# A second PSUM bank for the normalising broadcasts of four attention layers

## The chip, the cores and the metric

The kernel runs on the 8 cores of one Trainium2 chip. Each core computes one of the 8 sequences of the batch on its own, with all the weights, in one launch. The metric is the device time in microseconds of the slowest core.

## The reference, cut to what matters

Two layers, each with two attentions and two feed-forward blocks; every block is `x = x + f(layernorm(x))`, on x of 8 x 2048 x 1024 in float32. The change concerns the end of the four attentions. In all of them a head's output is a softmax over the keys applied to the values:

```python
attn = jax.nn.softmax(scores, axis=-1)
out = jnp.einsum('bhqk,bhkd->bhqd', attn, v)
...
return out @ Wout
```

The first has 8 heads of 128, causal, with a bias of rank one; the second 16 heads of 64, causal, with one null key per head; the third 16 heads of 64, causal. The fourth has 16 heads of 64 and three softmaxes per head (within windows of 128, over every fourth position, over all), whose mean is projected: `o = (o_loc + o_dil + o_glb) * (1.0 / 3.0)`. The feed-forward blocks are mixtures of experts and are not touched.

## The kernel before, in words

A core keeps x and the normalised x transposed in SBUF, 1024 channels by T = 2048 positions. The program is written as five lists of instructions, one per engine: `P.op(engine, fn, inc, waits)` appends an instruction to an engine's list with the semaphores it waits for, and `P.wait(engine, token)` appends a wait alone. The engines are "t" (TensorE, PE), "v" (VectorE, DVE), "s" (ScalarE, ACT), "g" (GpSimd, POOL, which issues most of the DMAs) and "y" (SyncE, SP). Each list is run strictly in order; each wait is an instruction of its own in it (`realize`, L125).

An attention first computes heads without dividing: for 512 queries at a time, TensorE makes scores, ScalarE their exponentials, and TensorE sums exponentials times values into PSUM. The sums of the exponentials, one row of 2048 per head, come out beside and are written to DRAM. When the heads are done, `RowBounce.recip_all` loads all the rows spread over 128 partitions, takes the reciprocals on ScalarE and writes them back to DRAM. Then comes the loop that the change edits, once for each head (in the fourth attention, for each head and softmax):

- `load_row` has POOL load the head's row of reciprocals into one of two row buffers. A load waits until the last matmul that read that buffer is done (`set_guard`).
- For each of four stretches of 512 positions (`s4`), one matmul with a column of ones (1 x 128) broadcasts the row to all partitions into a PSUM bank, and VectorE multiplies the head's output with that bank in place.
- After each stretch TensorE waits for the multiplication, so that the next broadcast may overwrite the bank.

The four loops are these. In `emit_attn_a` (aa): 8 heads, 32 steps, bank `qk_ps[0]`, matmul L609, multiplication L613; the output projection (L642) follows, whose weights POOL loads behind the last row. In `emit_attn_b` (ab): four groups of four heads, 16 steps per group, bank `nb_ps`, L1371 and L1375; the group's part of the output projection follows (L1390, banks `ab_yo0` and `nb_ps`), then the next group's projections (L1195). POOL's list has, behind the group's four row loads, the next group's weights (56 DMAs, then 16 for `ab_wo`), a memset and 8 small DMAs of the null keys (`ab_knull`); the next group's first matmul waits for all of them. In `emit_l1_attn_a` (ma): 16 heads, 64 steps, `nb_ps`, L1612 and L1616, then the projection L1640. In `emit_l1_attn_b` (mb): eight passes of two heads and three softmaxes, 24 steps per pass, `nb_ps`, L2312 and L2316; a second VectorE operation then copies or adds the product into `o_acc` (L2321, L2325 or L2330, by softmax), and TensorE waits for that one:

```python
                    P.wait("t", comb_last)
                bounce.set_guard(rb, bmm)
```

A pass ends with its part of the projection, one matmul (L2343) and one VectorE operation (L2350, L2354) per step, on the banks `mb_yo0` and `nb_ps` in turn.

Of the kernel before, what the change touches and what calls it, by code (L numbers as in the profile page):

```python
# [379 lines left out]
def emit_attn_a(P, ctx, C, xT, xnT, W):  # L380
# [17 lines left out]
    for h in range(H):  # L398
        P.dma("g", dirv[0:3, 2 * h:2 * h + 1], hd_sb[h:h + 1, 0:3],
              waits=[t2, mz] if h == 0 else [], sem="dv")  # L400
        P.dma("g", dirv[0:3, 2 * h + 1:2 * h + 2], hds_sb[h:h + 1, 0:3],
              waits=[sc] if h == 0 else [], sem="dv")
# [15 lines left out]
    qk_ps = [psb("aa_qkps%d" % i, [128, 512]) for i in range(2)]  # L418
# [26 lines left out]
    oev_by_head = {}  # L445
# [15 lines left out]
    for h in range(H):  # L461
# [49 lines left out]
        for which, src_t, dst, col in ((0, QTs[buf], qp_row, 2 * h),  # L511
                                       (1, KTs[buf], kp_row, 2 * h + 1)):
            for s4 in range(4):
                w = [qk_ev[(which, s4)]]
                if row_last is not None:
# [4 lines left out]
                    inc="st", waits=w)  # L520
# [8 lines left out]
        for qc in range(4):  # L529
# [17 lines left out]
            for kt in range(nkt):  # L547
# [7 lines left out]
                if last_exp[par] is not None:  # L555
# [4 lines left out]
                    waits=swaits)  # L560
# [3 lines left out]
                    inc="st")  # L564
# [6 lines left out]
                if kt >= 4 * qc:  # L571
# [4 lines left out]
                        waits=[etok])  # L576
# [4 lines left out]
            while pend:  # L581
# [4 lines left out]
                inc="sv", waits=[pvt])  # L586
# [15 lines left out]
    bounce.recip_all()  # L602
    P.wait("t", P.tok("sv"))
    norm_last = None
    for h in range(H):
        rap, rtok, rb = bounce.load_row(h)
        bmm = None
        for s4 in range(4):
            bmm = P.op("t", lambda e, s4=s4, rap=rap: e.matmul(  # L609
                qk_ps[0][:, 0:512], C["ones_row_b"][:],  # L610
                rap[0:1, s4 * 512:(s4 + 1) * 512], start=True, stop=True),
                inc="st", waits=[rtok, oev_by_head[h][s4]] if s4 == 0 else [])
            norm_last = P.op("v", lambda e, h=h, s4=s4: e.tensor_mul(  # L613
                O_all[:, h * T + s4 * 512: h * T + (s4 + 1) * 512],
                O_all[:, h * T + s4 * 512: h * T + (s4 + 1) * 512],
                qk_ps[0][:, 0:512]), inc="sv", waits=[bmm, oev_by_head[h][s4]])
            P.wait("t", norm_last)
        bounce.set_guard(rb, bmm)
    def load_wout(c, wbuf, guard):
        tk = None  # L620
# [10 lines left out]
    for c in range(NCH):  # L631
# [4 lines left out]
        for s4 in range(4):  # L636
# [4 lines left out]
            for hh in range(H):  # L641
# [5 lines left out]
                    waits=mmw if hh == 0 else [],  # L647
                    inc="st" if hh == H - 1 else None)
# [3 lines left out]
                inc="sv", waits=[mmtok])  # L652
# [421 lines left out]
def emit_attn_b(P, ctx, C, xT, xnT, W):  # L1074
# [62 lines left out]
    for g in range(4):  # L1137
# [224 lines left out]
            sums_guard = bounce[g].write(sums_sb[64:65, :], j, waits=[sev])  # L1362
        bounce[g].recip_all()
        norm_last = None
        for j in range(4):
            p, hh = j // 2, j % 2
            qbase = hh * 64
            rap, rtok, rb = bounce[g].load_row(j)
            bmm = None
            for s4 in range(4):  # L1370
                bmm = P.op("t", lambda e, s4=s4, rap=rap: e.matmul(  # L1371
                    nb_ps[:, 0:512], C["ones_row_b"][:],
                    rap[0:1, s4 * 512:(s4 + 1) * 512], start=True, stop=True),
                    inc="st", waits=[rtok] if s4 == 0 else [])
                norm_last = P.op("v", lambda e, p=p, qbase=qbase, s4=s4: e.tensor_mul(  # L1375
                    Oc[qbase:qbase + 64, p * T + s4 * 512: p * T + (s4 + 1) * 512],
                    Oc[qbase:qbase + 64, p * T + s4 * 512: p * T + (s4 + 1) * 512],
                    nb_ps[0:64, 0:512]), inc="sv", waits=[bmm])
                P.wait("t", norm_last)
            bounce[g].set_guard(rb, bmm)  # L1380
        mm = None
        ydone = None
# [25 lines left out]
def emit_l1_attn_a(P, ctx, C, xT, xnT, W):  # L1408
# [194 lines left out]
        prev_pe_done = pvsum_tok  # L1603
    bounce.recip_all()
    norm_last = None
    for h in range(H):
        hp, j = h // 2, h % 2
        qbase = j * 64
        rap, rtok, rb = bounce.load_row(h)
        bmm = None  # L1610
        for s4 in range(4):
            bmm = P.op("t", lambda e, s4=s4, rap=rap: e.matmul(  # L1612
                nb_ps[:, 0:512], C["ones_row_b"][:],
                rap[0:1, s4 * 512:(s4 + 1) * 512], start=True, stop=True),
                inc="st", waits=[rtok] if s4 == 0 else [])
            norm_last = P.op("v", lambda e, hp=hp, qbase=qbase, s4=s4: e.tensor_mul(  # L1616
                O_all[qbase:qbase + 64, hp * T + s4 * 512: hp * T + (s4 + 1) * 512],
                O_all[qbase:qbase + 64, hp * T + s4 * 512: hp * T + (s4 + 1) * 512],
                nb_ps[0:64, 0:512]), inc="sv", waits=[bmm, oev_by_head[h][s4]])
            P.wait("t", norm_last)  # L1620
        bounce.set_guard(rb, bmm)
    def load_wo(c, wbuf, guard):
        tk = None
# [360 lines left out]
def emit_l1_attn_b(P, ctx, C, xT, xnT, W):  # L1984
# [42 lines left out]
    for hp in range(8):  # L2027
# [275 lines left out]
            sums_guard = bounce.write(sums_sb[64:65, :], 3 * j + 2, waits=[sev])  # L2303
        bounce.recip_all()
        comb_last = None
        for j in range(2):
            qb = j * 64
            for pat, Osrc in ((0, Olo), (1, Odi), (2, Ogl)):
                rap, rtok, rb = bounce.load_row(3 * j + pat)
                bmm = None  # L2310
                for s4 in range(4):
                    bmm = P.op("t", lambda e, s4=s4, rap=rap: e.matmul(  # L2312
                        nb_ps[:, 0:512], C["ones_row_b"][:],
                        rap[0:1, s4 * 512:(s4 + 1) * 512], start=True, stop=True),
                        inc="st", waits=[rtok] if s4 == 0 else [])
                    t1 = P.op("v", lambda e, qb=qb, s4=s4, Osrc=Osrc: e.tensor_mul(  # L2316
                        otmp[qb:qb + 64, :], Osrc[qb:qb + 64, s4 * 512:(s4 + 1) * 512],
                        nb_ps[qb:qb + 64, 0:512]), inc="sv",
                        waits=[bmm] + ([comb_last] if comb_last is not None else []))
                    if pat == 0:  # L2320
                        comb_last = P.op("v", lambda e, qb=qb, s4=s4: e.tensor_copy(  # L2321
                            o_acc[qb:qb + 64, s4 * 512:(s4 + 1) * 512],
# [221 lines left out]
```

How the kernel before makes its waits and increments, by code:

```python
            def run(engine):  # L122
                for item in self.q[eng_name]:
                    if item[0] == "w":
                        engine.wait_ge(handles[item[1]], item[2])
                    else:
                        _, fn, inc, inc_k = item
                        ins = fn(engine)
                        if inc is not None:
                            ins.then_inc(handles[inc], inc_k)
```

## Time and profile before

| | us |
|---|---|
| median of three runs | 12466.97 |
| lowest and highest of them | 12447.5, 12495.32 |
| the profiled execution: time | 12522.6 |
| the profiled execution: span of its slowest core | 12521.0 |
| TensorE busy | 8919.9 (71%) |
| VectorE busy | 3360.4 (27%) |
| ScalarE busy | 3151.8 (25%) |

The shares are of the span. The profile shows the slowest core, core 5, and its times run from the span's start. PE is TensorE's matmuls and PEld its weight loads, which overlap them. A granted clock of 0.50 is 1.2 GHz, 1.00 is 2.4 GHz.

### The profile page before, as it was taken

The numbers are of one execution on the slowest core, as the hardware profiler recorded it, in microseconds if no ns is written. First come the engines' busy times: TensorE is split into PE (matmuls) and PEld (weight loads), VectorE is DVE, ScalarE is ACT, GpSimd is POOL, SyncE is SP. The second block draws the span as 40 slices with busy tenths as digits, with TensorE's granted clock in tenths as the row PEclk, the third lists the DMA queues.
The fourth block names the chain that finished last, engine by engine and source line by source line (L and its number), as shares of the span: only waits on it lengthen the run. The fifth ranks groups of instructions, "written<-read, shape, count | busy, mean of one in ns | idle before, by whom it ended". The sixth has DMA issues, their size and how long they took to land.

```text
span 12521.0 us, 99890 instructions; the slowest of 8 cores (12454.4 to 12521.0 us)
## 1 busy us (share of the span) xinstructions
PE 8919.9 (71%) x28458; PEld 2880.3 (23%) x28458; DVE 3360.4 (27%) x7099; ACT 3151.8 (25%) x5072; POOL 1175.1 (9%) x2125
## 2 busy tenths in 40 slices
PE   5897567875777754878688845876777777774677
PEld 1222222332122112323211112332121122221232
DVE  2111323323222333332322232112222222224211
ACT  2222100000443220000144511213333444432121
POOL 1100001021101100011100010110000000000111
PEclk6555678887556656878855576876555555555787
DMA  1000011121101101111100001110000000000112
GB/s 37 8 6 2 6 28 31 21 24 17 9 7 13 14 1 28 21 29 19 16 1 1 1 8 17 22 22 4 4 4 4 2 4 4 4 5 2 19 22 45
DMA packets 340359, 166.06 MB, mean 13 GB/s; under 512 B 249824, under 2 KB 324224, under 8 KB 337664
## 3 DMA queue, kind: packets, MB, share of 16 engines
q0 software_dynamic: 323712, 129.14, 9.0%
q1 hardware_dynamic: 12040, 22.14, 0.5%
q10 hardware_dynamic: 4096, 8.40, 0.4%
q8 instruction: 268, 4.39, 0.1%
q14 instruction: 243, 1.99, 0.1%
HBM read 269.93 MB, written 10.22 MB: 22 GB/s over the span
## 4 chain that ended last, share of the span: by engine, by line
PE 66%; DVE 15%; issue 7%; POOL 4%; ACT 4%; DMA 3%; DVEq 1%; ACTq 0%; SPq 0%; POOLq 0%
PE mb_pv L2264 4%; PE mb_sc L2245 4%; PE f_hps L1929 4%; PE f_hps_u L1929 4%; PE ab_pv L1294 3%; PE ma_sc L1565 3%; PE ab_sc L1320 3%; PE ma_pv L1547 2%; PE f_gps_u L922 2%; PE f_ups_u L930 2%; PE f_gps L922 2%; PE f_yps_u L952 2%; PE f_yps L952 2%; PE f_ups L930 2%; PE ln_sums_u L242 2%
## 5 line engine op out<-in xcount | busy, mean ns | idle before, releaser
L2253 ACT ACTIVATE mb_exp<-mb_sc,bias 128x512 bf16<-128x512 f32 x1024 | 701.0, 688 | 402.9 <-PE mb_sc L2245 399.4
L1328 ACT ACTIVATE ab_exp<-ab_sc,bias 128x512 bf16<-128x512 f32 x704 | 470.4, 687 | 891.5 <-PE ab_sc L1320 864.3
L2264 PE MATMUL mb_pv<-mb_exp,mb_vp 128*65 128x512 bf16 x992 | 627.9, 633 | 31.1 <-ACT mb_sums L2275 25.0
L2245 PE MATMUL mb_sc<-mb_qt,mb_kt 64*128 64x512 bf16 x1024 | 612.4, 604 | 0.0
L1573 ACT ACTIVATE ma_exp<-ma_sc,bias 128x512 bf16<-128x512 f32 x640 | 426.2, 687 | 469.1 <-PE ma_sc L1565 467.7
L1929 PE MATMUL f_hps<-xnT,f_wie 128*128 128x512 bf16 x2048 | 488.3, 404 | 46.8 <-DVE xT L1969 32.4
L1929 PE MATMUL f_hps_u<-xnT,f_wie_u 128*128 128x512 bf16 x2048 | 482.8, 401 | 46.6 <-DVE xT L1969 32.4
L1294 PE MATMUL ab_pv<-ab_exp,ab_vg 128*65 128x512 bf16 x704 | 432.2, 628 | 50.9 <-DVE ab_exp L1332 27.1
L1547 PE MATMUL ma_pv<-ma_exp,ma_vp 128*65 128x512 bf16 x640 | 391.0, 627 | 54.8 <-DVE ma_exp L1578 43.2
L1320 PE MATMUL ab_sc<-ab_qc,ab_kc 64*128 64x512 bf16 x640 | 361.4, 605 | 87.8 <-DVE ab_oc L1350 67.0
L1565 PE MATMUL ma_sc<-ma_qp,ma_kp 64*128 64x512 bf16 x640 | 362.1, 606 | 70.3 <-DVE ma_oall L1589 64.7
L2312 PE MATMUL mb_nb<-mb_b_r,ones_row_b 1*128 1x512 bf16 x192 | 111.3, 579 | 406.7 <-DVE mb_oacc L2330 155.7
L242 PE MATMUL ln_sums_u<-xT,ones_col_f 128*1 128x512 f32 x448 | 249.9, 641 | 187.4 <-DVE xnT L303 158.4
L2164 ACT ACTIVATE mb_exp<-mb_sc,bias 128x128 bf16<-128x128 f32 x256 | 90.6, 367 | 1076.2 <-PE mb_sc L2156 1070.7
L232 ACT ACTIVATE ln_xsq_u<-xT 128x1024 bf16<-128x1024 f32 x112 | 116.6, 1053 | 919.5 <-PE ln_sq_u L247 281.4
L568 ACT ACTIVATE aa_exp<-aa_scps,bias 128x512 bf16<-128x512 f32 x320 | 219.7, 687 | 399.4 <-PE aa_scps L561 399.4
L1916 ACT ACTIVATE f_h<-f_hps 128x512 bf16<-128x512 f32 x256 | 152.8, 597 | 594.5 <-PE f_hps L1929 594.5
L1916 ACT ACTIVATE f_h_u<-f_hps_u 128x512 bf16<-128x512 f32 x256 | 153.0, 598 | 584.4 <-PE f_hps_u L1929 584.4
L900 ACT ACTIVATE f_sgu_u<-f_gps_u 128x512 bf16<-128x512 f32 x128 | 76.4, 597 | 854.8 <-PE f_gps_u L922 854.8
L922 PE MATMUL f_gps_u<-xnT,f_wg_u 128*128 128x512 bf16 x1024 | 289.1, 434 | 0.0
L900 ACT ACTIVATE f_sgu<-f_gps 128x512 bf16<-128x512 f32 x128 | 76.4, 597 | 830.0 <-PE f_gps L922 830.0
L1929 PEld LDWEIGHTS f_hps<-xnT,f_wie 128*128 128x128 bf16 x2048 | 209.4, 103 | 325.5 <-issue 121.3
(535 smaller groups left out, 13194.5 us busy)
## 6 DMA issues: line engine op xcount, KB each, us to landing
f_wie<-L_ffn_input_experts POOLq DMA_DIRECT2D x128, 128.0 KB, 4.2
f_wie_u<-L_ffn_input_experts POOLq DMA_DIRECT2D x128, 128.0 KB, 4.1
xT<-xin SPq DMA_DIRECT2D x8, 1024.0 KB, 17.1
f_wg<-L_ffn_w_gate POOLq DMA_DIRECT2D x64, 128.0 KB, 8.4
f_wu<-L_ffn_w_up POOLq DMA_DIRECT2D x64, 128.0 KB, 8.5
f_wd<-L_ffn_w_down POOLq DMA_DIRECT2D x32, 256.0 KB, 6.3
f_wg_u<-L_ffn_w_gate POOLq DMA_DIRECT2D x64, 128.0 KB, 7.6
f_wu_u<-L_ffn_w_up POOLq DMA_DIRECT2D x64, 128.0 KB, 7.8
```

Source lines behind the costliest of these rows:

```text
L242: P.op("t", lambda e, c=c, lo=lo, h=h: e.matmul(sums_ps[h][:, 0:512], C["ones_col_f"][:], xT[:, c * T + lo + h * 512: c * T + lo + (h + 1) ...
L922: gmm = P.op("t", lambda e, c=c, ic=ic, s4=s4, buf=buf, gb=gb: e.matmul(g_ps[gb][:, 0:512], wg_sb[buf][:, c * 512 + ic * 128: c * 512 + (i ...
L930: umm = P.op("t", lambda e, c=c, ic=ic, s4=s4, buf=buf, gb=gb: e.matmul(u_ps[gb][:, 0:512], wu_sb[buf][:, c * 512 + ic * 128: c * 512 + (i ...
L952: mm = P.op("t", lambda e, c=c, s4=s4, ic=ic, buf=buf, yb=yb: e.matmul(y_ps[yb][:, 0:512], wd_sb[buf][:, ic * 1024 + c * 128: ic * 1024 + ...
L1294: tk = P.op("t", lambda e, j=j, vt_idx=vt_idx, kt=kt, nkt=nkt: e.matmul(pv_ps[:, 0:512], Vg[:, j * 1105 + vt_idx * 65: j * 1105 + (vt_idx ...
L1320: smm = P.op("t", lambda e, p=p, qbase=qbase, kt=kt, qc=qc, scp=scp: e.matmul(scp[:, 0:512], Kc[qbase:qbase + 64, p * T + kt * 128: p * T ...
L1547: tk = P.op("t", lambda e, j=j, kt=kt, nkt=nkt, buf=buf: e.matmul(pv_ps[:, 0:512], Vp[buf][:, j * 1040 + kt * 65: j * 1040 + (kt + 1) * 65 ...
L1565: smm = P.op("t", lambda e, buf=buf, qbase=qbase, kt=kt, qc=qc, scp=scp: e.matmul(scp[:, 0:512], Kp[buf][qbase:qbase + 64, kt * 128:(kt + ...
L1929: mm = P.op("t", lambda e, c=c, ic=ic, s4=s4, buf=buf, hb=hb: e.matmul(h_ps[hb][:, 0:512], wie[buf][:, c * 512 + ic * 128: c * 512 + (ic + ...
L2245: smm = P.op("t", lambda e, qb=qb, kt=kt, qc=qc, scp=scp: e.matmul(scp[:, 0:512], KT[qb:qb + 64, kt * 128:(kt + 1) * 128], QT[qb:qb + 64, ...
L2253: etok = P.op("s", lambda e, par=par, scp=scp: e.activation(out=expT[par][:, 0:512], in_=scp[:, 0:512], func=AF.Exp, scale=scale, bias=sh_ ...
L2264: tk = P.op("t", lambda e, j=j, kt2=kt2, qq2=qq2: e.matmul(pv_ps[:, 0:512], Vp[:, j * 1040 + kt2 * 65: j * 1040 + (kt2 + 1) * 65], expT[qq ...
```

## The change

Each of the four loops gets a second PSUM bank and uses the two in turn: `qk_ps[0]` and `qk_ps[1]` in the first, `nb_ps` and `yo_ps[0]` in the others. A broadcast matmul waits, after the row and whatever else it waited for, for the multiplication that last read its bank (`nb_guard`), that is, the one two steps earlier; the first two steps of a loop, a group or a pass have no such wait. In the first three loops the wait of TensorE for the multiplication of the same step is removed. In the fourth the line `P.wait("t", comb_last)`, which is not in the diff, stays. The number of matmuls and multiplications, their shapes and the DMAs are unchanged.

The diff is cut: the second loop is shown by its banks, its guard and its end, since its body is the third's with other names.

```diff
--- before.py
+++ after.py
@@ -602,19 +602,24 @@
     bounce.recip_all()
     P.wait("t", P.tok("sv"))
     norm_last = None
+    nb_guard = {}
     for h in range(H):
         rap, rtok, rb = bounce.load_row(h)
         bmm = None
         for s4 in range(4):
-            bmm = P.op("t", lambda e, s4=s4, rap=rap: e.matmul(
-                qk_ps[0][:, 0:512], C["ones_row_b"][:],
+            nb = (h * 4 + s4) % 2
+            w = [rtok, oev_by_head[h][s4]] if s4 == 0 else []
+            if nb_guard.get(nb) is not None:
+                w.append(nb_guard[nb])
+            bmm = P.op("t", lambda e, s4=s4, rap=rap, nb=nb: e.matmul(
+                qk_ps[nb][:, 0:512], C["ones_row_b"][:],
                 rap[0:1, s4 * 512:(s4 + 1) * 512], start=True, stop=True),
-                inc="st", waits=[rtok, oev_by_head[h][s4]] if s4 == 0 else [])
-            norm_last = P.op("v", lambda e, h=h, s4=s4: e.tensor_mul(
+                inc="st", waits=w)
+            norm_last = P.op("v", lambda e, h=h, s4=s4, nb=nb: e.tensor_mul(
                 O_all[:, h * T + s4 * 512: h * T + (s4 + 1) * 512],
                 O_all[:, h * T + s4 * 512: h * T + (s4 + 1) * 512],
-                qk_ps[0][:, 0:512]), inc="sv", waits=[bmm, oev_by_head[h][s4]])
-            P.wait("t", norm_last)
+                qk_ps[nb][:, 0:512]), inc="sv", waits=[bmm, oev_by_head[h][s4]])
+            nb_guard[nb] = norm_last
         bounce.set_guard(rb, bmm)
     def load_wout(c, wbuf, guard):
         tk = None
@@ -1362,21 +1367,27 @@
...
+        nbank2 = [nb_ps, yo_ps[0]]
+        nb_guard = {}
...
+                nb = (j * 4 + s4) % 2
+                w = [rtok] if s4 == 0 else []
+                if nb_guard.get(nb) is not None:
+                    w.append(nb_guard[nb])
...
+                    nbank2[nb][:, 0:512], C["ones_row_b"][:],
...
-                P.wait("t", norm_last)
...
+                nb_guard[nb] = norm_last
@@ -1603,21 +1614,27 @@
         prev_pe_done = pvsum_tok
     bounce.recip_all()
     norm_last = None
+    nbank3 = [nb_ps, yo_ps[0]]
+    nb_guard = {}
     for h in range(H):
         hp, j = h // 2, h % 2
         qbase = j * 64
         rap, rtok, rb = bounce.load_row(h)
         bmm = None
         for s4 in range(4):
-            bmm = P.op("t", lambda e, s4=s4, rap=rap: e.matmul(
-                nb_ps[:, 0:512], C["ones_row_b"][:],
+            nb = (h * 4 + s4) % 2
+            w = [rtok] if s4 == 0 else []
+            if nb_guard.get(nb) is not None:
+                w.append(nb_guard[nb])
+            bmm = P.op("t", lambda e, s4=s4, rap=rap, nb=nb: e.matmul(
+                nbank3[nb][:, 0:512], C["ones_row_b"][:],
                 rap[0:1, s4 * 512:(s4 + 1) * 512], start=True, stop=True),
-                inc="st", waits=[rtok] if s4 == 0 else [])
-            norm_last = P.op("v", lambda e, hp=hp, qbase=qbase, s4=s4: e.tensor_mul(
+                inc="st", waits=w)
+            norm_last = P.op("v", lambda e, hp=hp, qbase=qbase, s4=s4, nb=nb: e.tensor_mul(
                 O_all[qbase:qbase + 64, hp * T + s4 * 512: hp * T + (s4 + 1) * 512],
                 O_all[qbase:qbase + 64, hp * T + s4 * 512: hp * T + (s4 + 1) * 512],
-                nb_ps[0:64, 0:512]), inc="sv", waits=[bmm, oev_by_head[h][s4]])
-            P.wait("t", norm_last)
+                nbank3[nb][0:64, 0:512]), inc="sv", waits=[bmm, oev_by_head[h][s4]])
+            nb_guard[nb] = norm_last
         bounce.set_guard(rb, bmm)
     def load_wo(c, wbuf, guard):
         tk = None
@@ -2303,20 +2320,27 @@
             sums_guard = bounce.write(sums_sb[64:65, :], 3 * j + 2, waits=[sev])
         bounce.recip_all()
         comb_last = None
+        nbank4 = [nb_ps, yo_ps[0]]
+        nb_guard = {}
         for j in range(2):
             qb = j * 64
             for pat, Osrc in ((0, Olo), (1, Odi), (2, Ogl)):
                 rap, rtok, rb = bounce.load_row(3 * j + pat)
                 bmm = None
                 for s4 in range(4):
-                    bmm = P.op("t", lambda e, s4=s4, rap=rap: e.matmul(
-                        nb_ps[:, 0:512], C["ones_row_b"][:],
+                    nb = s4 % 2
+                    w = [rtok] if s4 == 0 else []
+                    if nb_guard.get(nb) is not None:
+                        w.append(nb_guard[nb])
+                    bmm = P.op("t", lambda e, s4=s4, rap=rap, nb=nb: e.matmul(
+                        nbank4[nb][:, 0:512], C["ones_row_b"][:],
                         rap[0:1, s4 * 512:(s4 + 1) * 512], start=True, stop=True),
-                        inc="st", waits=[rtok] if s4 == 0 else [])
-                    t1 = P.op("v", lambda e, qb=qb, s4=s4, Osrc=Osrc: e.tensor_mul(
+                        inc="st", waits=w)
+                    t1 = P.op("v", lambda e, qb=qb, s4=s4, Osrc=Osrc, nb=nb: e.tensor_mul(
                         otmp[qb:qb + 64, :], Osrc[qb:qb + 64, s4 * 512:(s4 + 1) * 512],
-                        nb_ps[qb:qb + 64, 0:512]), inc="sv",
+                        nbank4[nb][qb:qb + 64, 0:512]), inc="sv",
                         waits=[bmm] + ([comb_last] if comb_last is not None else []))
+                    nb_guard[nb] = t1
                     if pat == 0:
                         comb_last = P.op("v", lambda e, qb=qb, s4=s4: e.tensor_copy(
                             o_acc[qb:qb + 64, s4 * 512:(s4 + 1) * 512],
```

## Rows read from the trace of the kernel before

**Rows 1.** The page: the span, and the chain that ended last by engine.

```profile
span 12521.0 us, 99890 instructions; the slowest of 8 cores (12454.4 to 12521.0 us)
...
PE 66%; DVE 15%; issue 7%; POOL 4%; ACT 4%; DMA 3%; DVEq 1%; ACTq 0%; SPq 0%; POOLq 0%
```

**Rows 2.** Groups by line, TensorE: busy us, mean ns, idle before, releasers.

```profile
L2312 PE MATMUL mb_nb<-mb_b_r,ones_row_b 1*128 1x512 bf16 x192 | 111.3, 579 | 406.7 <-DVE mb_oacc L2330 155.7 <-DVE mb_oacc L2321 91.0 <-DVE mb_oacc L2325 87.2
...
L1371 PE MATMUL ab_nb<-ab_b_r,ones_row_b 1*128 1x512 bf16 x64 | 37.1, 580 | 92.8 <-DVE ab_oc L1375 57.4 <-DMA ab_b_r<-ab_b_scr 35.4
L1612 PE MATMUL ma_nb<-ma_b_r,ones_row_b 1*128 1x512 bf16 x64 | 37.1, 580 | 74.5 <-DVE ma_oall L1616 64.9 <-DMA ma_b_r<-ma_b_scr 9.6
...
L609 PE MATMUL aa_qkps<-aa_b_r,ones_row_b 1*128 1x512 bf16 x32 | 18.5, 579 | 42.3 <-DVE aa_oall L613 33.2 <-DMA aa_b_r<-aa_b_scr 9.1
```

**Rows 3.** Timeline, first attention's loop: start us, us, instruction, idle before.

```profile
1206.81 0.58 PE L609 MATMUL aa_qkps<-aa_b_r,ones_row_b 1*128 1x512 bf16 x1 [9.08 <-DMA aa_b_r<-aa_b_scr]
...
1246.56 0.58 PE L609 MATMUL aa_qkps<-aa_b_r,ones_row_b 1*128 1x512 bf16 x1 [1.22 <-DVE aa_oall L613]
1248.15 0.58 PE L609 MATMUL aa_qkps<-aa_b_r,ones_row_b 1*128 1x512 bf16 x1 [1.01 <-DVE aa_oall L613]
...
1259.73 0.58 PE L642 MATMUL aa_qkps<-aa_oall,aa_wout 128*128 128x512 bf16 x1 [1.22 <-DVE aa_oall L613]
```

**Rows 4.** Timeline, third attention's loop.

```profile
7216.61 0.58 PE L1612 MATMUL ma_nb<-ma_b_r,ones_row_b 1*128 1x512 bf16 x1 [9.56 <-DMA ma_b_r<-ma_b_scr]
...
7224.62 0.58 PE L1612 MATMUL ma_nb<-ma_b_r,ones_row_b 1*128 1x512 bf16 x1 [1.00 <-DVE ma_oall L1616]
...
7319.85 3.57 PE L1640 MATMUL ma_yo<-ma_oall,ma_wo 128*128 128x512 bf16 x8 [1.22 <-DVE ma_oall L1616]
```

**Rows 5.** Timeline, second attention, first group's loop and next group's start.

```profile
3360.62 0.58 PE L1371 MATMUL ab_nb<-ab_b_r,ones_row_b 1*128 1x512 bf16 x1 [8.71 <-DMA ab_b_r<-ab_b_scr]
...
3372.41 0.49 POOL L86 DMA_DIRECT2D ab_b_r<-ab_b_scr  x1 [5.69 <-PE ab_nb L1371]
...
3385.28 1.01 PE L1390 MATMUL ab_yo<-ab_oc,ab_wo 128*128 128x512 bf16 x2 [1.04 <-DVE ab_oc L1375]
...
3427.63 9.80 PE L1195 MATMUL ab_pr<-xnT,ab_wq 128*128 128x512 bf16 x32 [16.11 <-DMA ab_knull<-L_attn_b_k_geo_null]
```

**Rows 6.** Chain that ended last, same stretch: where it leaves the loop.

```profile
3371.32 0.59 PE ab_nb L1371
3372.95 0.55 POOL ab_wq L86
```

**Rows 7.** Timeline, fourth attention's projection, first pass (two banks).

```profile
8930.11 0.58 PE L2343 MATMUL mb_yo<-mb_oacc,mb_wo 128*128 128x512 bf16 x1 [0.34 <-DVE mb_yacc L2350]
...
8930.71 0.58 PE L2343 MATMUL mb_nb<-mb_oacc,mb_wo 128*128 128x512 bf16 x1
...
8931.63 0.58 PE L2343 MATMUL mb_yo<-mb_oacc,mb_wo 128*128 128x512 bf16 x1 [0.34 <-DVE mb_yacc L2350]
```

**Rows 8.** DMA issues: count, KB each, median us from issue to landing.

```profile
ma_wo<-L_attn_a_W_o POOLq DMA_DIRECT2D x64, 32.0 KB, 2.2
...
f_ws_r<-f_ws_scr POOLq DMA_DIRECT2D x24, 4.0 KB, 3.7
...
ma_b_r<-ma_b_scr POOLq DMA_DIRECT2D x16, 4.0 KB, 1.8
```

**Rows 9.** Timeline, POOL behind the third attention's last row load.

```profile
7306.65 8.47 POOL L86 DMA_DIRECT2D ma_wo<-L_attn_a_W_o  x16
```

**Rows 10.** Timeline, fourth attention's loop, first pass.

```profile
8886.27 0.58 PE L2312 MATMUL mb_nb<-mb_b_r,ones_row_b 1*128 1x512 bf16 x1 [2.39 <-DVE mb_oacc L2330]
...
8889.34 0.58 PE L2312 MATMUL mb_nb<-mb_b_r,ones_row_b 1*128 1x512 bf16 x1 [2.50 <-DVE mb_oacc L2330]
```

**Rows 11.** Busy us by stretch: PE, PEld, DVE, ACT, POOL, granted clock, DMA.

```profile
7216.60:7319.80 103.20, 37.10 (x64) 6.32 (x64) 43.58 (x64) 0.00 (x0) 15.24 (x30) 0.50 0.06 6
8930.00:8950.00 20.00, 15.19 (x27) 2.79 (x27) 16.93 (x27) 0.00 (x0) 0.00 (x0) 0.50 0.00 0
```

More of the change, by code:

```diff
@@ L1370, in emit_attn_b @@
             for s4 in range(4):
-                bmm = P.op("t", lambda e, s4=s4, rap=rap: e.matmul(
-                    nb_ps[:, 0:512], C["ones_row_b"][:],
+                nb = (j * 4 + s4) % 2
[4 more added lines that the diff above has]
+                    nbank2[nb][:, 0:512], C["ones_row_b"][:],
                     rap[0:1, s4 * 512:(s4 + 1) * 512], start=True, stop=True),
-                    inc="st", waits=[rtok] if s4 == 0 else [])
-                norm_last = P.op("v", lambda e, p=p, qbase=qbase, s4=s4: e.tensor_mul(
+                    inc="st", waits=w)
+                norm_last = P.op("v", lambda e, p=p, qbase=qbase, s4=s4, nb=nb: e.tensor_mul(
                     Oc[qbase:qbase + 64, p * T + s4 * 512: p * T + (s4 + 1) * 512],
                     Oc[qbase:qbase + 64, p * T + s4 * 512: p * T + (s4 + 1) * 512],
-                    nb_ps[0:64, 0:512]), inc="sv", waits=[bmm])
-                P.wait("t", norm_last)
+                    nbank2[nb][0:64, 0:512]), inc="sv", waits=[bmm])
+                nb_guard[nb] = norm_last
             bounce[g].set_guard(rb, bmm)
@@ L2311, in emit_l1_attn_b @@
                 for s4 in range(4):
-                    bmm = P.op("t", lambda e, s4=s4, rap=rap: e.matmul(
-                        nb_ps[:, 0:512], C["ones_row_b"][:],
+                    nb = s4 % 2
+                    w = [rtok] if s4 == 0 else []
+                    if nb_guard.get(nb) is not None:
+                        w.append(nb_guard[nb])
+                    bmm = P.op("t", lambda e, s4=s4, rap=rap, nb=nb: e.matmul(
+                        nbank4[nb][:, 0:512], C["ones_row_b"][:],
                         rap[0:1, s4 * 512:(s4 + 1) * 512], start=True, stop=True),
-                        inc="st", waits=[rtok] if s4 == 0 else [])
-                    t1 = P.op("v", lambda e, qb=qb, s4=s4, Osrc=Osrc: e.tensor_mul(
+                        inc="st", waits=w)
+                    t1 = P.op("v", lambda e, qb=qb, s4=s4, Osrc=Osrc, nb=nb: e.tensor_mul(
                         otmp[qb:qb + 64, :], Osrc[qb:qb + 64, s4 * 512:(s4 + 1) * 512],
-                        nb_ps[qb:qb + 64, 0:512]), inc="sv",
+                        nbank4[nb][qb:qb + 64, 0:512]), inc="sv",
                         waits=[bmm] + ([comb_last] if comb_last is not None else []))
+                    nb_guard[nb] = t1
                     if pat == 0:
```

## The prediction

> **What bounds the kernel now.** I read the page first. The profiled execution spans 12521 us on the slowest core and took 12522.6 us, and the chain that ended last is two thirds TensorE, with VectorE next [rows 1]. So the kernel waits mostly on matmuls, and an edit pays only where TensorE stands on that chain and waits. Next come the groups of TensorE by line, to find the four normalising loops that the diff edits. The reader is to see the right-hand side of each row: the broadcast matmuls of L609, L1371, L1612 and L2312 have far more idle time ahead of them than work, and what ended nearly all of it is the multiplication on VectorE that reads the same bank, or, in the last loop, the operation behind it [rows 2]. The loops are a ping-pong of two engines on one bank.
>
> Then the timeline inside each loop, for the length of one step: the idle time printed in brackets plus the matmul's 0.58 us. It is 1.01 + 0.58 = 1.59 us in the first attention [rows 3], 1.00 + 0.58 = 1.58 in the third [rows 4] and in the second 1.513: its eighth matmul starts 3371.32 - 3360.62 = 10.70 us after its first, seven steps of which one, the start of a head's row, is 0.11 dearer (below) [rows 5, 6]. Start to finish, first broadcast to first matmul of the output projection, the loops take 52.92 us (1206.81 to 1259.73), 103.24 us (7216.61 to 7319.85) and 24.66 us (3360.62 to 3385.28, one group of four) [rows 3 to 5]. The chain of waits shows one thing that the loops don't: in the second attention it leaves the loop in the middle, for the DMA queue of POOL, and it is back on TensorE only when the next group starts, at 3427.63 [rows 5, 6].
>
> **The change part by part.**
>
> *Loops one and three, fully opened.* The wait for the multiplication of the same step goes, and each matmul waits for the multiplication two steps earlier. A bank's own cycle (matmul, multiplication, release) stays one old step, but two banks share it. The kernel already has a loop of just this form: the output projection of the fourth attention, one matmul and one VectorE operation per step on two banks. There a pair takes 8930.11 to 8931.63, 1.52 us, and the second bank follows the first by 0.60 us [rows 7]. That is a bank's cycle, so VectorE does not stretch it. A pair in loop one then takes 1.59 us. With 32 steps the last matmul starts at 15 x 1.59 + 0.60 = 24.45 us, and the projection follows it as it does now, 0.58 + 1.22 = 1.80 us later [rows 3]: 26.25 us instead of 52.92, a gain of 26.7. Loop three has 64 steps: 31 x 1.58 + 0.60 + 1.80 = 51.4 instead of 103.24, a gain of 51.9.
>
> What must keep up: rows and weights. A row load is issued by POOL when the last matmul of the head two before is done. In loop two the eighth matmul starts at 3371.32 and the load that it releases is issued at 3372.41, 1.09 us later [rows 5, 6]. It lands 1.8 us after issue [rows 8], so a row is there about 3.0 us after that matmul. It is wanted after one head and one step: 0.99 + 2 x 1.59 = 4.2 us. It stays hidden with 1.2 us to spare (1.0 in loop two). Behind the last row load, eight weight DMAs of the projection stand on POOL's queue, 8.47 / 16 = 0.53 us apart [rows 9], landing 2.2 us after issue [rows 8]. In loop one the last row load is released by step 24, at 11 x 1.59 + 0.60 = 18.1; the weights are there at 18.1 + 1.09 + 0.48 + 7 x 0.53 + 2.2 = 25.6, against a projection due at 26.25. In loop three it is 50.7 against 51.4. Hidden, by 0.6 us each; if that cover fails, a microsecond or two is lost, once per loop. The added guard waits cost nothing here: a guard comes last in the list, so the waits for the row and for the head's output are done while TensorE waits anyway.
>
> *Loop two, four groups of 16 steps.* By the same sum a group takes 7 x 1.513 + 0.60 + 0.58 + 1.04 = 12.8 us instead of 24.66, a gain of 11.8. After the fourth group the layer norm follows at once and gets all of it. After the first three it doesn't: TensorE then stands idle for 16.11 us until the null keys land [rows 5], and these lie on POOL's queue behind 72 weight DMAs that start when the fourth row load has been issued [rows 6]; I found the same chain at the two later boundaries. That load is released by the eighth matmul, which moves from 10.70 to 3 x 1.513 + 0.60 = 5.15 us. So these groups gain 5.55 each, 16.6 together; the other 6 us of each become more waiting on POOL. Together 28.4.
>
> *Loop four, 24 steps in each of eight passes.* The diff leaves the wait for the combining operation where it is, behind every step. The second bank buys nothing, since no matmul starts before the whole step has ended. The edit adds a wait: from the third step of a pass on, TensorE also waits for an older multiplication that is long done. A wait that is already satisfied isn't free. The first step of a row waits for the row as well, and its idle time is 2.50 us where the step before it has 2.39 [rows 10]; in loop one, with two more waits, it is 1.22 against 1.01 [rows 3]. That is 0.11 us for each, and the matmul behind it is on the chain at every step: queued behind the waiting matmul are the multiplication, the combining operation and with them the next step. 22 x 8 = 176 waits x 0.11 = 19.4 us lost. The bounds: nothing, if the wait is taken while the engine is stalled (the two rows speak against it), and 0.21, the price of two in loop one, which is 37. I take 0.11, since the row with one satisfied extra wait in this very loop shows it.
>
> **Sum:** 26.7 + 51.9 + 28.4 - 19.4 = 87.6 us. From the profiled execution's 12522.6 us that leaves 12435; it was 0.4% above the median of the runs, and as the gain is made of fixed steps I take it from the median: 12467 - 88 = 12379 us, 0.7% faster.
>
> **The rivals.**
>
> *The faster clock.* A busier TensorE might be granted 2.4 GHz in the opened loops. At present they run at a granted clock of 0.50, that is 1.2 GHz, and so does the projection of the fourth attention, which has exactly the density that the loops will have (15.19 of 20 us busy) [rows 11]. This is why I give it little. If it came, 512 columns would take 0.21 us less (427 against 213 ns), a pair too, and 15 + 31 + 16 pairs give 13 us more: 12366. The Trainium skill, "TensorE: Matmul & The Clock Gate" (What's actually happening), says that the array goes from 1.2 to 2.4 GHz when it has been busy; by that rule the opened loops would rise, and the row of the equally dense projection does not agree.
>
> *A second bank gains nothing.* Then the loops keep their pitch, and only loop four's waits are left: 12467 + 19 = 12486. For it speaks only that something unseen would have to bind; [rows 7] speak against it. The same page (HAM oscillation) reports a kernel where a second PSUM buffer gave no further gain; there the wait was for a DMA, here [rows 2] name VectorE.
>
> *Rows pace the loops.* If row loads landed 3.7 us after issue, as loads of the same size do in the feed-forward layer [rows 8], a row would come 0.7 to 0.9 us late. That is about 0.75 for each pair of heads behind the first, 3 + 7 + 4 = 14 times, 10 us: 12390.
>
> *Loop four takes it back, the slower side.* One mechanism, the added waits on TensorE in loop four. They cancel the 107 us of the others if each costs 107 / 176 = 0.61 us, and make the kernel 0.5% slower from 0.96 us on. At 0.25 each the gain shrinks to 63 us, 12404. The dearest row shows 0.11 for one, so this needs a price that the trace doesn't have.
>
> **How the numbers follow.** About 0.5%, 62 us, is what a measurement of this kernel can tell from no change. The forecast has 0.66, within 12350 to 12410: the waits of loop four free or doubled move it by 19 us, late rows by 10. The median moves too: the three runs shown lie from 19 us below to 28 above theirs. So a gain of 88 us can read as one below 62, and I count 0.07 of the 0.66 as no change. The faster clock or free waits have 0.10, rows that pace 0.05 (most of it still faster), no gain from a second bank 0.07, dear waits in loop four 0.12, of which 0.05 end slower. That makes 0.73 faster, 0.22 the same, 0.05 slower. The range reaches from the faster clock with free waits (12347) less a part of the spread, 12335, to the forecast with doubled waits and late rows (12408) plus the rest of it, 12430.
>
> **What would show it.** In the opened loops: pairs of matmuls 0.6 us apart and 1.5 to 1.6 us per pair, the loops 26, 51 and 13 us long, row loads that wait for TensorE and never the other way round. At the group boundaries of loop two: TensorE idle some 22 us instead of 16, released by the null keys as now. In loop four: idle time ahead of the matmuls 0.11 us longer at nearly all steps, with the same releasers. The prediction is wrong if the chain in loop one or three names a row load or a weight DMA, if a pair takes over 1.7 us, if the boundaries gain the full 11.8, or if the idle time in loop four doesn't move.

## The result, and the profile after

The kernel after took 12376.32 us, the median of 42 runs (12248.98 to 12599.64), beside 12472.45 us for the kernel before in as many runs (12324.01 to 12661.81). The ratio is 0.9922, with a 95% interval of 0.9896 to 0.9948: 0.8% faster, some 97 us, and anything from 65 to 130 us by the interval. Ratios here and below leave out runs in which one half of the chip ran at a lower clock, while the medians are over all runs, so the two don't agree to the last digit.

The profiled execution of after took 12325.3 us. Its page, span and chain that ended last by engine (answers to [rows 1]):

```profile
span 12323.7 us, 100054 instructions; the slowest of 8 cores (12213.4 to 12323.7 us)
...
PE 66%; DVE 15%; issue 7%; POOL 4%; ACT 4%; DMA 3%; DVEq 1%; ACTq 0%; SPq 0%; POOLq 0%
```

The shares are the same to the per cent: the loops are a small part of the span. The count of instructions rose by 164: 324 guards came, 160 waits went. The difference of the two profiled spans, 197 us, is not the gain, and the groups by line say why. Six groups of the feed-forward layers, whose code is the same in both (gate, up and down matmuls, 1024 of each), are busy for 1627.1 us in all before and for 1533.8 after, 93 us less, at 378 to 418 ns each instead of 396 to 434: TensorE was granted more clock there in this execution, 0.90 on average against 0.81 over the last three of the six groups. So what the change did is read from its own stages.

The groups by line of after for TensorE (busy us, mean ns, idle before and what ended it), answers to [rows 2]:

```profile
L2335 PE MATMUL mb_nb<-mb_b_r,ones_row_b 1*128 1x512 bf16 x96 | 55.7, 580 | 244.2 <-DVE mb_oacc L2354 81.8 <-DMA mb_b_r<-mb_b_scr 71.9 <-DVE mb_oacc L2345 50.0
L2335 PE MATMUL mb_yo<-mb_b_r,ones_row_b 1*128 1x512 bf16 x96 | 55.6, 580 | 180.5 <-DVE mb_oacc L2354 80.6 <-DVE mb_oacc L2349 52.8 <-DVE mb_oacc L2345 47.1
L1200 PE MATMUL ab_pr<-xnT,ab_wq 128*128 128x512 bf16 x128 | 37.6, 466 | 146.7 <-DMA ab_knull<-L_attn_b_k_geo_null 146.7
...
L1629 PE MATMUL ma_nb<-ma_b_r,ones_row_b 1*128 1x512 bf16 x32 | 18.6, 580 | 22.0 <-DVE ma_oall L1633 12.5 <-DMA ma_b_r<-ma_b_scr 9.5
...
L1382 PE MATMUL ab_nb<-ab_b_r,ones_row_b 1*128 1x512 bf16 x32 | 18.5, 580 | 45.4 <-DMA ab_b_r<-ab_b_scr 35.3 <-DVE ab_oc L1386 10.1
...
L614 PE MATMUL aa_qkps<-aa_b_r,ones_row_b 1*128 1x512 bf16 x32 | 18.4, 580 | 16.0 <-DMA aa_b_r<-aa_b_scr 9.0 <-DVE aa_oall L618 6.7
```

Three readings. The waits of loops one to three for VectorE fell from 33.2 to 6.7 us, from 57.4 to 10.1 and from 64.9 to 12.5; the matmul itself still takes 580 ns. In loop four the idle time, less the 71.9 us for the first row of each pass, is 244.2 + 180.5 - 71.9 = 352.8 us against 155.7 + 91.0 + 87.2 = 333.9 before [rows 2]: 19 us more. And the group starts of the second attention (L1200) wait 146.7 us for the null keys, 18.5 more than the 128.2 of before:

```profile
L1195 PE MATMUL ab_pr<-xnT,ab_wq 128*128 128x512 bf16 x128 | 37.1, 461 | 128.2 <-DMA ab_knull<-L_attn_b_k_geo_null 128.2
```

The timeline of the first attention's loop (start us, busy us, instruction and count, idle before and its releaser), beside [rows 3]:

```profile
1204.61 1.01 PE L614 MATMUL aa_qkps<-aa_b_r,ones_row_b 1*128 1x512 bf16 x2 [9.03 <-DMA aa_b_r<-aa_b_scr]
1206.55 1.18 PE L614 MATMUL aa_qkps<-aa_b_r,ones_row_b 1*128 1x512 bf16 x2 [0.93 <-DVE aa_oall L618]
1208.13 1.18 PE L614 MATMUL aa_qkps<-aa_b_r,ones_row_b 1*128 1x512 bf16 x2 [0.41 <-DVE aa_oall L618]
...
1228.79 1.18 PE L614 MATMUL aa_qkps<-aa_b_r,ones_row_b 1*128 1x512 bf16 x2 [0.41 <-DVE aa_oall L618]
1230.97 2.29 PE L647 MATMUL aa_qkps<-aa_oall,aa_wout 128*128 128x512 bf16 x5 [1.01 <-DVE aa_oall L618]
```

Pairs 1.59 us apart, each from the third on with one wait of 0.41 us, and a loop of 26.36 us instead of 52.92. The pair at 1208.13 begins a head and so has two more waits, for the row and the head's output; it waits no longer than the pair at 1228.79, which begins none. The projection at its end is released by VectorE, not by its weights. The third attention's loop, beside [rows 4]:

```profile
7066.28 0.58 PE L1629 MATMUL ma_nb<-ma_b_r,ones_row_b 1*128 1x512 bf16 x1 [9.49 <-DMA ma_b_r<-ma_b_scr]
...
7067.86 0.58 PE L1629 MATMUL ma_nb<-ma_b_r,ones_row_b 1*128 1x512 bf16 x1 [0.57 <-DVE ma_oall L1633]
7068.46 0.58 PE L1629 MATMUL ma_yo<-ma_b_r,ones_row_b 1*128 1x512 bf16 x1
...
7117.54 1.87 PE L1657 MATMUL ma_yo<-ma_oall,ma_wo 128*128 128x512 bf16 x4 [1.01 <-DVE ma_oall L1633]
```

The second bank follows the first by 0.60 us and waits for nothing; the loop takes 51.26 us instead of 103.24. The second attention, first group and the next group's start, beside [rows 5]:

```profile
3324.93 0.58 PE L1382 MATMUL ab_nb<-ab_b_r,ones_row_b 1*128 1x512 bf16 x1 [8.81 <-DMA ab_b_r<-ab_b_scr]
...
3331.16 0.48 POOL L86 DMA_DIRECT2D ab_b_r<-ab_b_scr  x1 [2.55 <-PE ab_yo L1382]
...
3337.65 1.01 PE L1401 MATMUL ab_yo<-ab_oc,ab_wo 128*128 128x512 bf16 x2 [0.94 <-DVE ab_oc L1386]
...
3386.02 2.29 PE L1200 MATMUL ab_pr<-xnT,ab_wq 128*128 128x512 bf16 x5 [22.09 <-DMA ab_knull<-L_attn_b_k_geo_null]
```

The loop takes 12.72 us instead of 24.66. But the next group starts after an idle time of 22.09 us instead of 16.11. The chain that ended last, same stretch, beside [rows 6]:

```profile
3330.08 0.59 PE ab_yo L1382
3331.70 0.55 POOL ab_wq L86
...
3384.06 1.83 DMA ab_knull<-L_attn_b_k_geo_null
```

It leaves the loop at the eighth matmul, 5.15 us after the first instead of 10.70, and is on POOL's list from there to the null keys, as before. In the fourth attention's loop, two steps of the first pass, beside [rows 10]:

```profile
8670.86 0.58 PE L2335 MATMUL mb_nb<-mb_b_r,ones_row_b 1*128 1x512 bf16 x1 [2.50 <-DVE mb_oacc L2354]
...
8677.12 0.58 PE L2335 MATMUL mb_nb<-mb_b_r,ones_row_b 1*128 1x512 bf16 x1 [2.60 <-DVE mb_oacc L2354]
```

An ordinary step waits 2.50 us where it waited 2.39, and the first of a row 2.60 where it waited 2.50: 0.10 to 0.11 each, with VectorE's combining operation as releaser in both.

The sum from these stages: loop one 52.92 - 26.36 = 26.6 us; loop three 103.24 - 51.26 = 52.0; loop two 4 x (24.66 - 12.72) = 47.8, less the 18.5 that the group starts give back, 29.3; loop four -18.8. That is 89 us, inside the interval of the measured ratio.

### The profile page after: what moved, and what is told of

Its sections match the earlier page's. It is cut to its first block, busy times and chain, and to the rows that moved or that the text cites. A ratio compares the mean times of both kernels' runs of the same rounds, so it can differ in the third digit from the quotient of the medians.

```text
span 12323.7 us, 100054 instructions; the slowest of 8 cores (12213.4 to 12323.7 us)
## 1 busy us (share of the span) xinstructions
PE 8787.3 (71%) x28458; PEld 2852.5 (23%) x28458; DVE 3357.7 (27%) x7099; ACT 3150.0 (26%) x5072; POOL 1175.1 (10%) x2125
## 4 chain that ended last, share of the span: by engine, by line
PE 66%; DVE 15%; issue 7%; POOL 4%; ACT 4%; DMA 3%; DVEq 1%; ACTq 0%; SPq 0%; POOLq 0%
PE mb_pv L2281 4%; PE mb_sc L2262 4%; PE f_hps L1946 4%; PE f_hps_u L1946 4%; PE ab_pv L1299 3%; PE ma_sc L1576 3%; PE ab_sc L1325 3%; PE ma_pv L1558 2%; PE f_gps L927 2%; PE f_yps L957 2%; PE f_ups L935 2%; PE f_yps_u L957 2%; PE f_gps_u L927 2%; PE f_ups_u L935 2%; PE ln_sums_u L242 2%
## 5 line engine op out<-in xcount | busy, mean ns | idle before, releaser
L1946 PEld LDWEIGHTS f_hps_u<-xnT,f_wie_u 128*128 128x128 bf16 x2048 | 208.1, 102 | 321.0 <-issue 104.7
L1342 DVE TENSOR_TENSOR ab_exp<-ab_exp,sb_maskw 128x512 bf16<-128x512 bf16 x256 | 108.9, 426 | 627.5 <-ACT ab_exp L1333 627.5
L927 PE MATMUL f_gps<-xnT,f_wg 128*128 128x512 bf16 x1024 | 275.9, 418 | 0.0
```

The costliest lines, as they stand in the source:

```text
L927: gmm = P.op("t", lambda e, c=c, ic=ic, s4=s4, buf=buf, gb=gb: e.matmul(g_ps[gb][:, 0:512], wg_sb[buf][:, c * 512 + ic * 128: c * 512 + (i ...
L1946: mm = P.op("t", lambda e, c=c, ic=ic, s4=s4, buf=buf, hb=hb: e.matmul(h_ps[hb][:, 0:512], wie[buf][:, c * 512 + ic * 128: c * 512 + (ic + ...
```

## The experiments

All start from the kernel after. Their ratios are to the kernel before, run beside them on the same chip (17 runs each: 12519.8 us for the experiment that keeps the waits, the one with four banks and the last, 12526.36 for the other four). Most of these intervals are about 1% to either side and can't separate terms of 20 us, so the verdicts rest on stages in the profiles. None was run beside the kernel after, so what one gains or loses on it is read from stages alone. The granted clock was 0.50 in each loop whose length is compared.

**Loop four as before, the rest changed.** Does loop four's edit cost what the waits say, and does its second bank give nothing?

```diff
-        nbank4 = [nb_ps, yo_ps[0]]
-        nb_guard = {}
...
-                    nb = s4 % 2
-                    w = [rtok] if s4 == 0 else []
-                    if nb_guard.get(nb) is not None:
-                        w.append(nb_guard[nb])
...
-                        nbank4[nb][:, 0:512], C["ones_row_b"][:],
...
-                        inc="st", waits=w)
+                        nb_ps[:, 0:512], C["ones_row_b"][:],
...
+                        inc="st", waits=[rtok] if s4 == 0 else [])
...
```

> The changed kernel with its fourth loop as it was before: one bank, no guard. The forecast's theory (each satisfied wait in the fourth loop costs 0.11 us on the chain): the idle time of TensorE ahead of the 192 broadcasts falls from 425 to 407 us, and the kernel is 19 us faster than the changed one, about 115 us (0.9%) faster than before. The rival (the added waits are free and loop four's 18 us are chance): the idle time stays near 425 us and the time is that of the changed kernel, about 96 us faster than before.

Measured: 12317.11 us, ratio 0.9899 (0.9818 to 0.9981). The group of its broadcasts:

```profile
L2329 PE MATMUL mb_nb<-mb_b_r,ones_row_b 1*128 1x512 bf16 x192 | 111.3, 580 | 407.2 <-DVE mb_oacc L2347 155.5 <-DVE mb_oacc L2338 91.0 <-DVE mb_oacc L2342 87.2
```

The three waits for VectorE are those of before to 0.2 us (333.7 against 333.9). So the edit of loop four costs 19 us and brings nothing; 18.8 / 176 = 0.107 us for each added wait.

**The guard six times.** Is it the wait that costs, or the second bank? The same wait, long satisfied, is written six times in loop four: 5 x 176 = 880 more.

```diff
-                        w.append(nb_guard[nb])
+                        w += [nb_guard[nb]] * 6
```

> The changed kernel with each guard wait of the fourth loop written six times, five more satisfied waits at 176 places. Theory: 5 x 176 x 0.107 = 94 us slower than the changed kernel, which brings it back to the time of before (within 0.2%), idle time ahead of the broadcasts 425 + 94 = 519 us. Rival (satisfied waits are taken while the engine is stalled, and the 18 us of loop four come from the second bank): time and idle time as in the changed kernel.

Measured: 12523.15 us, ratio 0.9974 (0.9899 to 1.0049). What ended TensorE's idle time in loop four, by releaser (us, times):

```profile
  DVE mb_oacc L2354: 197.3, 64
  DVE mb_oacc L2345: 125.1, 63
  DVE mb_oacc L2349: 123.6, 56
```

That is 446.0 us, against 352.7 in the kernel after (162.4, 97.1 and 93.2): 93.3 us more, 0.106 for each of the 880. The price is linear in the number of waits, and it is on the path. The rival in which a satisfied wait is taken while the engine stalls anyway falls for these waits, which stand in TensorE's list behind the wait that stalls it.

**The waits kept in loops one to three.** Two banks as in the change, and the old wait put back behind each multiplication:

```diff
             nb_guard[nb] = norm_last
+            P.wait("t", norm_last)
```

> The changed kernel with TensorE's wait for the same step's multiplication put back in the first three loops: two banks and guards, but no step may begin before the last has ended. Theory (the gain of these loops comes from the removed wait alone, and a guard that is then satisfied costs 0.11 us): loop one 32 x 1.70 + 1 = 56 us and loop three 64 x 1.69 + 1 = 110 us, against 26.4 and 51.3 in the changed kernel and 52.9 and 103.2 before; the kernel about 35 us (0.3%) slower than before. Rival (the second bank itself helps, for instance because a matmul and a multiplication no longer meet in one bank): a step is shorter than the 1.59 and 1.58 us of before.

Measured: 12575.16 us, ratio 1.0018 (0.9929 to 1.0106). The timeline of the third attention's loop:

```profile
7242.70 0.58 PE L1631 MATMUL ma_nb<-ma_b_r,ones_row_b 1*128 1x512 bf16 x1 [9.61 <-DMA ma_b_r<-ma_b_scr]
7244.28 0.58 PE L1631 MATMUL ma_yo<-ma_b_r,ones_row_b 1*128 1x512 bf16 x1 [1.00 <-DVE ma_oall L1635]
7245.97 0.58 PE L1631 MATMUL ma_nb<-ma_b_r,ones_row_b 1*128 1x512 bf16 x1 [1.11 <-DVE ma_oall L1635]
...
7352.75 2.72 PE L1660 MATMUL ma_yo<-ma_oall,ma_wo 128*128 128x512 bf16 x6 [1.22 <-DVE ma_oall L1635]
```

The second step, which has no guard yet, waits 1.00 us as it did before; the third, with one, 1.11; the loop is 110 us long against 103.24 before. What ended TensorE's idle time in the three loops, VectorE's rows (us, times):

```profile
  DVE aa_oall L618: 36.4, 31
...
  DVE ab_oc L1387: 63.4, 60
...
  DVE ma_oall L1635: 71.7, 63
```

Against 33.2, 57.4 and 64.9 us in [rows 2] that is 16.0 more over 148 guards: 0.108 each. So the whole gain is in the wait that was removed. A second bank whose matmul still waits for the step before is a loss. The Trainium skill, "Perfetto Trace Analysis" (Optimizing Tensor Performance, Matmuls), advises that independent groups of matmuls rotate through PSUM banks so that the evacuation of one overlaps the next; the loops agree only where the wait goes too, 51.26 us with the rotation and no wait, 110 with both.

**The fourth attention opened.** The wait that the change left there is removed.

```diff
-                    P.wait("t", comb_last)
                 bounce.set_guard(rb, bmm)
```

> The changed kernel without TensorE's wait for the combining operation in the fourth loop, so that its two banks can work. Theory (there the wait that the change left was what held the loop): a step takes VectorE's two operations end to end, 0.78 + 0.29, 0.42 or 1.29 us and 0.1 between steps, 1.17, 1.30 and 2.17 us by softmax, against about 2.1, 2.2 and 3.1 in the changed kernel. A pass's loop takes 38 us instead of 60, eight passes save 174 us, and the kernel is about 270 us (2.1%) faster than before. Rival (VectorE or the row loads hold loop four anyway): it saves less than 40 us on the changed kernel, and matmuls wait for row loads, or row loads no longer for matmuls.

Measured: 12263.38 us, ratio 0.9731 (0.9590 to 0.9872). The timeline of its first pass, TensorE, and then three operations of VectorE:

```profile
8762.23 0.58 PE L2335 MATMUL mb_nb<-mb_b_r,ones_row_b 1*128 1x512 bf16 x1 [8.92 <-DMA mb_b_r<-mb_b_scr]
...
8770.60 0.58 PE L2335 MATMUL mb_yo<-mb_b_r,ones_row_b 1*128 1x512 bf16 x1 [1.59 <-DVE mb_otmp L2339]
8772.77 0.58 PE L2335 MATMUL mb_nb<-mb_b_r,ones_row_b 1*128 1x512 bf16 x1 [1.60 <-DVE mb_otmp L2339]
...
8800.82 0.59 PE L2366 MATMUL mb_yo<-mb_oacc,mb_wo 128*128 128x512 bf16 x1 [2.70 <-DVE mb_oacc L2349]
```

```profile
8769.77 0.68 DVE L2339 TENSOR_TENSOR mb_otmp<-mb_odi,mb_yo 64x512 bf16<-64x512 bf16 x1
8770.56 1.29 DVE L2354 TENSOR_TENSOR mb_oacc<-mb_oacc,mb_otmp 64x512 bf16<-64x512 bf16 x1
8771.95 0.68 DVE L2339 TENSOR_TENSOR mb_otmp<-mb_odi,mb_nb 64x512 bf16<-64x512 bf16 x1
```

A pass takes 38.59 us from its first broadcast to its projection, against 60.02 in the kernel after (8656.45 to 8716.47): 21.4 us in each of eight passes, 171 in all. VectorE now runs its two operations per step back to back, 0.68 and 1.29 us in a pitch of 2.18 in the second softmax, and TensorE's matmul is hidden under them. Here the bound is VectorE's work. This is the larger prize in the fourth loop, and the change left it.

**The next group's weights earlier.** In the second attention POOL's DMAs of the next group's weights move from behind the row loads to behind the group's projections.

```diff
-    for g in range(4):
+    def load_group(g, guard, wo_guard):
...
+    wtok = load_group(0, [], None)
+    for g in range(4):
...
         proj_done_tok = P.tok("st")
+        nwtok = load_group(g + 1, [proj_done_tok], prev_pe_done) if g < 3 else None
```

> The changed kernel with the next group's 72 weight loads of the second attention put on POOL's queue before the group's row loads, right behind its projections. Theory (the first three groups gain only half because POOL starts the weights behind the fourth row load): the idle time at a group's start falls from 22 us to 7 us, what the memset and the eight null key loads take after the last matmul; 3 x 15 = 45 us faster than the changed kernel, about 140 us (1.1%) faster than before. Rival (the null keys' own guard holds the boundary, or the loads are slowed when they run beside the attention): idle time still over 18 us, no faster than the changed kernel.

Measured: 12379.98 us, ratio 0.9894 (0.9790 to 0.9998). The group of the group starts' first matmuls, and the first of the later starts in the timeline:

```profile
L1203 PE MATMUL ab_pr<-xnT,ab_wq 128*128 128x512 bf16 x128 | 38.3, 472 | 97.4 <-DMA ab_knull<-L_attn_b_k_geo_null 97.4
```

```profile
3393.51 0.49 POOL L86 DMA_DIRECT2D ab_knull<-L_attn_b_k_geo_null  x1
...
3395.42 4.85 PE L1203 MATMUL ab_pr<-xnT,ab_wq 128*128 128x512 bf16 x11 [6.29 <-DMA ab_knull<-L_attn_b_k_geo_null]
```

The waits fall from 146.7 to 97.4 us, 16.4 at each of three boundaries. What is left of a boundary, 6.29 us, is the memset and the small DMAs of the null keys, which wait for the old group's last matmul. The loads are not slowed elsewhere by as much: from its first projection to its last the second attention takes 1407.6 us against 1454.0 in the kernel after. So the weights on POOL's list were what swallowed half of the gain of loop two's first three groups, as the prediction had it.

**Four banks in loops one to three.** What bounds a pair now: the bank's cycle or VectorE?

```diff
+    nbank1 = [qk_ps[0], qk_ps[1], sc_ps[0], sc_ps[1]]
...
-            nb = (h * 4 + s4) % 2
+            nb = s4
...
-    nbank3 = [nb_ps, yo_ps[0]]
+    nbank3 = [nb_ps, yo_ps[0], pr_ps[0], pr_ps[1]]
```

> The changed kernel with four banks in turn in the first three loops, the two more being idle score or projection banks. Theory (a bank's own cycle of 1.59 us sets the pace, VectorE has 0.3 us to spare in each pair): a step falls from 0.79 us to VectorE's 0.61 to 0.65, loop three from 51.3 to 41 to 44 us, loop one from 26.4 to 21 to 23; row loads are wanted after five steps, 3.1 us, and take 3.0, so they may now be seen as waits; with the output projection's weights the last 2 us of the loops may go to them. About 15 to 20 us faster than the changed kernel. Rival (VectorE or the row loads pace the loops already with two banks): the loops keep 51 and 26 us.

Measured: 12386.55 us, ratio 0.9882 (0.9778 to 0.9986). The timeline of loop three, the first matmul behind loop one, and a window of loop three (length, busy us of PE, PEld, DVE, ACT, POOL, then granted clock):

```profile
7219.20 0.58 PE L1630 MATMUL ma_nb<-ma_b_r,ones_row_b 1*128 1x512 bf16 x1
7219.80 0.58 PE L1630 MATMUL ma_yo<-ma_b_r,ones_row_b 1*128 1x512 bf16 x1
7220.39 1.18 PE L1630 MATMUL ma_pr<-ma_b_r,ones_row_b 1*128 1x512 bf16 x2
7221.70 0.58 PE L1630 MATMUL ma_nb<-ma_b_r,ones_row_b 1*128 1x512 bf16 x1
```

```profile
1218.94 3.57 PE L648 MATMUL aa_qkps<-aa_oall,aa_wout 128*128 128x512 bf16 x8 [2.58 <-DMA aa_wout<-L_attn_a_Wout]
```

```profile
7195.10:7235.00 39.90, 36.02 (x64) 6.29 (x64) 38.70 (x63) 0.00 (x0) 11.71 (x24) 0.50 0.09 8
```

Four steps take 2.50 us, 0.63 each, and no row of the loop shows TensorE waiting for VectorE any more. VectorE is busy for 38.70 of 39.9 us; TensorE, with 0.60 us from one matmul to the next, isn't far from full either. Loops one and three each wait once for a row load, 0.36 and 0.56 us. Loop three shrinks from 51.26 to 41.0 us (7195.08 to 7236.08) and loop one from 26.36 to 21.24, at whose end the projection waits 2.58 us for its weights where it waited 1.01 for VectorE: hidden by two banks, they are late with four. POOL begins to load them 6.38 us before the projection here (1212.56 to 1218.94) and began 6.37 before it in the kernel after (1224.60 to 1230.97), so there, by this measure, they came just in time. So with two banks a pair is the cycle of one bank, and the cover of loop one's weights was thinner than the prediction's 0.6 us.

**All together.** Four banks, the fourth loop open, the weights earlier, and the memsets that precede the null keys and values waiting for the old group's last product of exponentials and values instead of its last matmul:

```diff
         kz = P.op("g", lambda e: e.memset(knull[:], 0.0),
-                  waits=[prev_pe_done] if prev_pe_done is not None else [], inc="sg")
+                  waits=[prev_pv] if prev_pv is not None else [], inc="sg")
```

> All together: the changed kernel with four banks in the first three loops, the fourth loop without the wait for the combining operation, the second attention's weights ahead of the row loads, and its null keys and values cleared as soon as the last product with the values is done instead of after the output projection. Theory: the parts add up, 174 us from loop four, 49 from the weights, 17 more as TensorE's 6 us of waiting at each of three group starts vanish, 15 to 20 from the banks: 255 to 260 us faster than the changed kernel, 350 us (2.8%) faster than before. Rival (one part's gain is given back in another, by POOL's queue above all): under 2.2%.

Measured: 12108.0 us, ratio 0.9728 (0.9661 to 0.9795), 2.7% faster than the kernel before. The groups by line show the group starts:

```profile
L1205 PE MATMUL ab_pr<-xnT,ab_wq 128*128 128x512 bf16 x127 | 30.2, 399 | 82.5 <-DMA ab_knull<-L_attn_b_k_geo_null 79.0 <-DVE xT L1414 3.5
```

Of 82.5 us, 79.0 are the first group's start; the three boundaries wait 3.5 together. The version beats both kernels: its slowest run, 12202.85 us, is below the fastest of either.

## Why the prediction was right, step by step

- *A pair is one bank's cycle.* Right: 1.59 us in loop one and 1.58 in loop three, the second bank 0.60 behind, lengths 26.36, 51.26 and 12.72 us where 26.25, 51.4 and 12.8 were worked out. The experiment with four banks shows that it is the cycle and not VectorE that binds a pair, since the pitch fell from 0.79 to 0.63 us per step when more banks shared the cycle. That the guards cost nothing in these loops, because each comes last in its list, is right too: pairs that begin a head wait 0.41 us like those that don't.
- *Rows and weights stay hidden.* Right: POOL's row load waits 2.55 us for TensorE, and both projections are released by VectorE, though in loop one the weights came with less than the 0.6 us to spare. The rival in which rows pace the loops didn't come.
- *The first three groups of loop two gain less.* Right in mechanism, with a small error in size: 11.94 - 18.5 / 3 = 5.8 us for each where 5.55 was worked out; the idle time is 22.09 where "some 22" stood. Moving the weights took 49 us off these waits, which shows that POOL's list held them.
- *Loop four loses a wait per step.* Right: 18.8 us against 19.4, with the same releasers, and the price holds from one wait to six.
- *The faster clock.* It didn't come. The opened loops run at a granted clock of 0.50, which is 1.2 GHz, as before [rows 11]:

```profile
1204.60:1231.00 26.40, 18.39 (x33) 3.14 (x34) 20.59 (x32) 0.00 (x0) 9.30 (x19) 0.50 0.15 13
...
7066.30:7117.50 51.20, 36.94 (x64) 6.24 (x64) 41.16 (x64) 0.00 (x0) 13.09 (x27) 0.50 0.09 8
```

- *A second bank gains nothing; dear waits in loop four.* The first is what happens when the old wait stays (ratio 1.0018), not here. The second needs 0.61 us per wait to cancel the gain; it is 0.107.
- *The sum.* 87.6 us were forecast, the stages add up to 89.0, and the forecast of 12379 us stands beside a median of 12376.32. The ratio says some 97 us; the difference of 8 is inside its interval, and I have no stage to show for it. That the total agrees so closely is partly luck: the runs of one kernel spread over 350 us.

## What to carry to other kernels

In a ping-pong of two engines, look for the wait before the bank: a second buffer pays only where the engine no longer waits for the step before, and then a pair costs one cycle of a bank, until the engine that empties them is full. Follow each saved microsecond to the next join: half of what three of the second loop's four groups gained was given back at a DMA queue that the loop's middle, not its end, releases. Count the waits that an edit adds on an engine whose every instruction is on the path: those already satisfied are not free where they stand behind the wait that holds the engine, and in these loops they were free ahead of it.

## What was unexpected of the hardware

- A satisfied wait on TensorE that stands behind the wait which holds the engine cost the same in three kernels with 176, 880 and 148 of them: 0.107, 0.106 and 0.108 us. In loop four the old wait already held the engine for 1.3 to 2.8 us per step, and the added one hid in none of it. Its place in the list decides. Before the change the two waits that begin a head in loop one stood behind the wait for the multiplication, and 1.01 us became 1.22 [rows 3]; after it they stand ahead of the guard, and 0.41 us stays 0.41. Whether loop four's guards would be free ahead of its old wait was not run.
- With four banks TensorE was busy for 36.02 of 39.9 us and was still granted 0.50. The Trainium skill, "TensorE: Matmul & The Clock Gate" (What's actually happening), has the array rise to 2.4 GHz when it has been busy; these rows don't agree with that. Before the change the same loop ran at 0.50 too [rows 11]. In the kernel after, the clock does rise, from 1.2 to 2.4 GHz, in the projection right behind loop one, whose matmuls are 128 rows deep and leave no gap (columns as in [rows 11]):

```profile
1231.00:1235.00 4.00, 4.00 (x10) 1.45 (x11) 0.34 (x1) 0.00 (x0) 2.08 (x4) 0.50 0.57 51
...
1239.00:1243.00 4.00, 4.00 (x20) 1.83 (x19) 1.90 (x3) 0.00 (x0) 1.80 (x4) 1.00 0.09 8
```

  The fourth attention's projection, as deep but with waits between its matmuls, stays at 0.50 [rows 11]. What makes the difference stays open here.
- TensorE's busy time in the same feed-forward matmuls differed by 93 us between the two profiled executions, as much as the change is worth.
